# Sigmoid attention in groups of four units instead of two, with the PSUM banks dealt out anew

## The edit

The loop over units goes in groups of four: scores of four units, a projection if one is due, then mix of the four units before. The PSUM banks are dealt out as three pairs of score banks (two before), one accumulator (two before) and one projection bank (two before). The ring of sigmoids holds eight. Scores of unit u wait for the sigmoid of unit u - 3 (u - 2 before). Jobs sit at groups 1, 2 and 3 of a span of four (1, 3 and 5 of eight before). The values of the first batch, sixteen chunks, are projected into the six score banks, and VectorE and ScalarE take turns in emptying them; before, they went through the two projection banks and VectorE alone.

```diff
-    RING = 4
+    GROUP, SLOTS, RING = 4, 3, 8
     y_hi = m.sb("y_hi", [P, 2, BLK], F16)
     y_lo = m.sb("y_lo", [P, 2, BLK], F16)
     v = m.sb("v", [P, 2, CHUNKS, HEADS, D])
     sig = m.sb("sig", [P, RING, 2, BLK])
     accS = m.sb("accS", [P, 2, BLK])
-    ps_s = [m.ps(f"ps_s{i}", [P, 2, BLK]) for i in range(2)]
-    acc = [m.ps(f"acc{i}", [P, BLK]) for i in range(2)]
-    ps_p = [m.ps(f"ps_p{i}", [P, BLK]) for i in range(2)]
+    ps_s = [m.ps(f"ps_s{i}", [P, 2, BLK]) for i in range(SLOTS)]
+    acc = m.ps("acc", [P, BLK])
+    ps_p = m.ps("ps_p", [P, BLK])
     qk_mm, sig_ok, pv_mm, p_mm, p_read, o_read = map(m.sem, ("qk_mm", "sig_ok", "pv_mm", "p_mm", "p_read", "o_read"))
+    v0_mm, v0_read = m.sem("v0_mm"), [m.sem(f"v0_read_{engine}") for engine in ("dve", "act")]
+    FIRST = 2 * SLOTS
+
+    def first_bank(c):
+        return ps_s[c % FIRST // 2][:, c % 2, :]
     BLOCKS = BATCH * QB
     SPANS = BLOCKS * PAIRS
     UNITS = SPANS * CHUNKS
-    GROUPS = CHUNKS // 2
-    Y_AT, END_AT, V_AT = 1, 3, 5
-
-    y_done, v_done, jobs = {0: 1}, {c: c + 2 for c in range(CHUNKS)}, CHUNKS + 1
+    GROUPS = CHUNKS // GROUP
+    Y_AT, END_AT, V_AT = 1, 2, 3
...
             def bank():
-                if job >= 2:
-                    pe.wait_ge(p_read, job - 1)
-                return ps_p[job % 2]
+                if job >= 1:
+                    pe.wait_ge(p_read, job)
+                return ps_p
...
+            def first_v(c):
+                if c >= FIRST:
+                    pe.wait_ge(v0_read[c % 2], (c - FIRST) // 2 + 1)
+                rhs = w_v[:, :, :].rearrange("p a f -> p (a f)")
+                nc.tensor.matmul(first_bank(c), x_hi[:, c * P:(c + 1) * P], rhs, start=True, stop=False)
+                nc.tensor.matmul(first_bank(c), x_lo[:, c * P:(c + 1) * P], rhs, start=False, stop=True).then_inc(v0_mm, 1)
...
-                if u >= 2:
-                    pe.wait_ge(sig_ok, u - 1)
+                if u == 0:
+                    for reader in v0_read:
+                        pe.wait_ge(reader, CHUNKS // 2)
+                if u >= SLOTS:
+                    pe.wait_ge(sig_ok, u - SLOTS + 1)
...
-                        last = nc.tensor.matmul(ps_s[u % 2][:, h, :], xs[rows, t * P:(t + 1) * P], ys[rows, n % 2, :],
+                        last = nc.tensor.matmul(ps_s[u % SLOTS][:, h, :], xs[rows, t * P:(t + 1) * P], ys[rows, n % 2, :],
...
-                if j == 0 and hp == 0 and blk >= 2:
-                    pe.wait_ge(o_read, blk - 1)
+                if j == 0 and hp == 0 and blk >= 1:
+                    pe.wait_ge(o_read, blk)
                 for h in range(2):
-                    last = nc.tensor.matmul(acc[blk % 2][h * D:(h + 1) * D, :], v[:, b % 2, j, 2 * hp + h, :], sig[:, u % RING, h, :],
+                    last = nc.tensor.matmul(acc[h * D:(h + 1) * D, :], v[:, b % 2, j, 2 * hp + h, :], sig[:, u % RING, h, :],
...
             for c in range(CHUNKS):
-                project_v(c)
-                job += 1
+                first_v(c)
             for n in range(SPANS):
                 for g in range(GROUPS):
-                    u = n * CHUNKS + 2 * g
-                    scores(u)
-                    scores(u + 1)
+                    u = n * CHUNKS + GROUP * g
+                    for i in range(GROUP):
+                        scores(u + i)
...
-                    if u >= 2:
-                        mix(u - 2)
-                        mix(u - 1)
-            mix(UNITS - 2)
-            mix(UNITS - 1)
+                    if u >= GROUP:
+                        for i in range(GROUP):
+                            mix(u - GROUP + i)
+            for i in range(GROUP):
+                mix(UNITS - GROUP + i)
             turn_out(BLOCKS - 1)
...
             act.preload_act_table(ACT.Sigmoid)
+            for c in range(1, CHUNKS, 2):
+                act.wait_ge(v0_mm, c + 1)
+                nc.scalar.activation(v[:, 0, c, :, :].rearrange("p h f -> p (h f)"), first_bank(c), ACT.Copy,
+                                     scale=1.0 / (X_UP * M_UP)).then_inc(v0_read[1], 1)
             for u in range(UNITS):
                 act.wait_ge(qk_mm, u + 1)
                 if u >= RING:
                     act.wait_ge(pv_mm, u - RING + 1)
-                nc.scalar.activation(sig[:, u % RING, :, :], ps_s[u % 2][:, :, :], ACT.Sigmoid,
+                nc.scalar.activation(sig[:, u % RING, :, :], ps_s[u % SLOTS][:, :, :], ACT.Sigmoid,
...
-                nc.vector.tensor_copy(accS[:, blk % 2, :], acc[blk % 2][:, :]).then_inc(o_read, 1)
+                nc.vector.tensor_copy(accS[:, blk % 2, :], acc[:, :]).then_inc(o_read, 1)
...
             split_y(0)
             job += 1
-            for c in range(CHUNKS):
-                take_v(c)
-                job += 1
+            for c in range(0, CHUNKS, 2):
+                dve.wait_ge(v0_mm, c + 1)
+                nc.vector.tensor_scalar(v[:, 0, c, :, :].rearrange("p h f -> p (h f)"), first_bank(c),
+                                        1.0 / (X_UP * M_UP), None, ALU.mult).then_inc(v0_read[0], 1)
...
```

More of the change, by code:

```diff
@@ L1599, in sigmoid_attention @@
     UNITS = SPANS * CHUNKS
-    GROUPS = CHUNKS // 2
-    Y_AT, END_AT, V_AT = 1, 3, 5
-    y_done, v_done, jobs = {0: 1}, {c: c + 2 for c in range(CHUNKS)}, CHUNKS + 1
+    GROUPS = CHUNKS // GROUP
+    Y_AT, END_AT, V_AT = 1, 2, 3
+    y_done, v_done, jobs = {0: 1}, {}, 1
     for n in range(SPANS):
@@ L1663, in mix @@
                 pe.wait_ge(sig_ok, u + 1)
-                if n % (QB * PAIRS) == 0:
+                if n % (QB * PAIRS) == 0 and b >= 1:
                     pe.wait_ge(p_read, v_done[b * CHUNKS + j])
-                if j == 0 and hp == 0 and blk >= 2:
-                    pe.wait_ge(o_read, blk - 1)
+                if j == 0 and hp == 0 and blk >= 1:
+                    pe.wait_ge(o_read, blk)
                 for h in range(2):
-                    last = nc.tensor.matmul(acc[blk % 2][h * D:(h + 1) * D, :], v[:, b % 2, j, 2 * hp + h, :], sig[:, u % RING, h, :],
+                    last = nc.tensor.matmul(acc[h * D:(h + 1) * D, :], v[:, b % 2, j, 2 * hp + h, :], sig[:, u % RING, h, :],
                                             start=j == 0 and hp == 0, stop=j == CHUNKS - 1 and hp == PAIRS - 1)
@@ L1714, in split_y @@
                 dve.wait_ge(p_mm, job + 1)
-                nc.vector.tensor_scalar(y_hi[:, n % 2, :], ps_p[job % 2][:, :], Y_UP / (X_UP * M_UP), None, ALU.mult)
+                nc.vector.tensor_scalar(y_hi[:, n % 2, :], ps_p[:, :], Y_UP / (X_UP * M_UP), None, ALU.mult)
                 dve.drain()
-                nc.vector.scalar_tensor_tensor(y_lo[:, n % 2, :], ps_p[job % 2][:, :], Y_UP / (X_UP * M_UP), y_hi[:, n % 2, :],
+                nc.vector.scalar_tensor_tensor(y_lo[:, n % 2, :], ps_p[:, :], Y_UP / (X_UP * M_UP), y_hi[:, n % 2, :],
                                                ALU.mult, ALU.subtract).then_inc(p_read, 1)
@@ L1721, in take_v @@
                 dve.wait_ge(p_mm, job + 1)
-                nc.vector.tensor_scalar(v[:, t // CHUNKS % 2, t % CHUNKS, :, :].rearrange("p h f -> p (h f)"), ps_p[job % 2][:, :],
+                nc.vector.tensor_scalar(v[:, t // CHUNKS % 2, t % CHUNKS, :, :].rearrange("p h f -> p (h f)"), ps_p[:, :],
                                         1.0 / (X_UP * M_UP), None, ALU.mult).then_inc(p_read, 1)
@@ L1727, in take_out @@
                 tiles = resid[:, blk * (BLK // P):(blk + 1) * (BLK // P), :].rearrange("p t d -> p (t d)")
-                nc.vector.scalar_tensor_tensor(tiles, ps_p[job % 2][:, 0:BLK // 2], 0.0, tiles, ALU.max, ALU.add).then_inc(p_read, 1)
+                nc.vector.scalar_tensor_tensor(tiles, ps_p[:, 0:BLK // 2], 0.0, tiles, ALU.max, ALU.add).then_inc(p_read, 1)
             def evict(blk):
                 dve.wait_ge(pv_mm, (blk + 1) * PAIRS * CHUNKS)
-                nc.vector.tensor_copy(accS[:, blk % 2, :], acc[blk % 2][:, :]).then_inc(o_read, 1)
+                nc.vector.tensor_copy(accS[:, blk % 2, :], acc[:, :]).then_inc(o_read, 1)
             split_y(0)
             job += 1
-            for c in range(CHUNKS):
-                take_v(c)
-                job += 1
+            for c in range(0, CHUNKS, 2):
+                dve.wait_ge(v0_mm, c + 1)
+                nc.vector.tensor_scalar(v[:, 0, c, :, :].rearrange("p h f -> p (h f)"), first_bank(c),
+                                        1.0 / (X_UP * M_UP), None, ALU.mult).then_inc(v0_read[0], 1)
             for n in range(SPANS):
```

## The computation

```python
B, S, F, H = (4, 256, 64, 8)          # called with x of 4 x 2048 x 64, so s = 2048, f = 64, h = 8
b, s, f = q_input.shape               # q_input is the layer norm of the residual
h = Wq.shape[1] // f
q = (q_input.reshape(b * s, f) @ Wq).reshape(b, s, f, h)
k = (q_input.reshape(b * s, f) @ Wk).reshape(b, s, f, h)
v = (q_input.reshape(b * s, f) @ Wv).reshape(b, s, f, h)
qkt = jnp.einsum('bifh,bjfh->bijh', q, k)
attn = jax.nn.sigmoid(qkt * SCALE)    # no normalisation over j
wv = jnp.einsum('bijh,bjfh->bifh', attn, v)
out = jax.nn.relu(wv.reshape(b * s, f * h) @ Wo)
return out.reshape(b, s, f)
```

## Where the time went without the edit

| what | value |
|---|---|
| median of three runs | 2974.61 us (2973.55 to 2979.16) |
| the profiled execution, its own time | 2973.81 us |
| its span in the trace | 2971.8 us |
| PE busy in the span | 2515.9 us (85%) |
| ACT busy in the span | 1599.2 us (54%) |
| DVE busy in the span | 868.0 us (29%) |
| mean granted TensorE clock | 0.91 of full speed |
| mix, 4096 PE rows (line 1669) | 991.6 us busy |
| scores, 3 x 2048 PE rows (line 1656) | 393.9 + 388.4 + 388.4 us busy |
| sigmoid, 1024 ACT rows (line 1706) | 992.5 us busy |

### Its profile

The page is one execution under the profiler, slowest core; times in us unless marked ns, Lnnn a source line. Parts: engine busy times, 40 slices in busy tenths (PEclk is TensorE's granted clock), DMA queues, the critical chain, the costliest instruction groups (busy, mean ns, idle before and its releaser), DMA issues. The chain is left out here.

```text
span 2971.8 us, 39066 instructions
## 1 busy us (share of the span) xinstructions
PE 2515.9 (85%) x16063; PEld 1038.0 (35%) x16063; DVE 868.0 (29%) x1627; ACT 1599.2 (54%) x2214; POOL 101.2 (3%) x112
## 2 busy tenths in 40 slices
PE   5533746658499799999999999999999999999856
PEld 3323645547333323233233233233233233233222
DVE  5476767667423520000000000000000000000164
ACT  3548575663255455555555555555555555555422
POOL 5300000000100000000000000000000000000010
PEclk9767767678599899999999999999999999999978
DMA  4212101111000000000000000000000000000001
GB/s 48 28 40 57 30 29 30 29 30 58 8 0 0 13 1 1 1 1 1 1 1 1 1 1 1 1 1 1 1 1 1 1 1 1 1 1 1 4 0 28
DMA packets 54492, 33.66 MB, mean 11 GB/s; under 512 B 17934, under 2 KB 52470, under 8 KB 54070
## 3 DMA queue, kind: packets, MB, share of 16 engines
q1 hardware_dynamic: 51254, 26.32, 3.2%
q0 software_dynamic: 3072, 4.98, 1.5%
HBM read 26.83 MB, written 4.46 MB: 11 GB/s over the span
## 5 line engine op out<-in xcount | busy, mean ns | idle before, releaser
L1706 ACT ACTIVATE sigmoid_attention_sig<-sigmoid_attention_ps_s 128x1024 f32<-128x1024 f32 x1024 | 992.5, 1021 | 767.4 <-PE sigmoid_attention_ps_s L1656 767.4
L1669 PE MATMUL sigmoid_attention_acc<-sigmoid_attention_sig,sigmoid_attention_v 128*64 128x512 f32 x4096 | 991.6, 605 | 0.0
L1669 PEld LDWEIGHTS sigmoid_attention_acc<-sigmoid_attention_sig,sigmoid_attention_v 128*64 128x64 f32 x4096 | 248.3, 136 | 504.6 <-issue 342.2
L1656 PE MATMUL sigmoid_attention_ps_s<-sigmoid_attention_y_hi,sigmoid_attention_x_hi 64*128 64x512 f16 x2048 | 393.9, 381 | 0.6 <-ACT sigmoid_attention_sig L1706 0.5
L1656 PE MATMUL sigmoid_attention_ps_s<-sigmoid_attention_y_lo,sigmoid_attention_x_hi 64*128 64x512 f16 x2048 | 388.4, 376 | 0.0
L1656 PE MATMUL sigmoid_attention_ps_s<-sigmoid_attention_y_hi,sigmoid_attention_x_lo 64*128 64x512 f16 x2048 | 388.4, 376 | 0.0
L1656 PEld LDWEIGHTS sigmoid_attention_ps_s<-sigmoid_attention_y_hi,sigmoid_attention_x_hi 64*128 64x128 f16 x2048 | 99.0, 93 | 476.3 <-ACT sigmoid_attention_sig L1706 313.1
L1715 DVE TENSOR_SCALAR sigmoid_attention_y_hi<-sigmoid_attention_ps_p 128x512 f16<-128x512 f32 x64 | 44.3, 692 | 743.7 <-PE sigmoid_attention_ps_p L1631 743.7
L1722 DVE TENSOR_SCALAR sigmoid_attention_v<-sigmoid_attention_ps_p 128x512 f32<-128x512 f32 x64 | 43.8, 690 | 524.9 <-PE sigmoid_attention_ps_p L1637 524.5
L1656 PEld LDWEIGHTS sigmoid_attention_ps_s<-sigmoid_attention_y_hi,sigmoid_attention_x_lo 64*128 64x128 f16 x2048 | 99.7, 94 | 121.2
L1052 PE MATMUL state_space_layers_ps_s<-state_space_layers_u,tate_space_layers_turned 128*64 128x64 f32 x1024 | 47.3, 274 | 104.5 <-DVE state_space_layers_u L934 68.9
(11 more groups left out here) (387 smaller groups left out, 2454.9 us busy)
## 6 DMA issues: line engine op xcount, KB each, us to landing
state_space_layers_toep<-kernel_rows SPq DMA_DIRECT2D x32, 512.0 KB, 5.1
parked_resid<-all_resid SPq DMA_DIRECT2D x1, 2048.0 KB, 6.7
state_space_layers_u<-parked_resid SPq DMA_DIRECT2D x1, 2048.0 KB, 7.7
out_h<-end_turned SPq DMA_DIRECT2D x8, 256.0 KB, 3.1
embed_tokens_rows<-in_rows,embed_tokens_index POOLq DMA_INDIRECT x64, 3.6
expert_mixture_w<-in_L_ffn_W SPq DMA_DIRECT2D x6, 64.0 KB
state_space_layers_w_in<-in_L_attn_Wout SPq DMA_DIRECT2D x8, 32.0 KB, 4.0
tate_space_layers_b_left<-in_L_attn_bout SPq DMA_DIRECT2D x1, 256.0 KB, 4.8
```

The costliest lines, as they stand in the source:

```text
L1656: last = nc.tensor.matmul(ps_s[u % 2][:, h, :], xs[rows, t * P:(t + 1) * P], ys[rows, n % 2, :], start=part == 0, stop=part == 2)
L1669: last = nc.tensor.matmul(acc[blk % 2][h * D:(h + 1) * D, :], v[:, b % 2, j, 2 * hp + h, :], sig[:, u % RING, h, :], start=j == 0 and hp = ...
L1706: nc.scalar.activation(sig[:, u % RING, :, :], ps_s[u % 2][:, :, :], ACT.Sigmoid, scale=SCALE / (X_UP * Y_UP)).then_inc(sig_ok, 1)
```

## Expected

The prediction took TensorE to bound the attention, with the spacing of its matmuls as what can move. It summed 2974.6 - 67 - 4 + 20 = 2924 us and predicted 2922 us, range 2898 to 2946.

## Timing with the edit

Change in run time: -2.3%.

| kernel | median of the runs | ratio to before, 95% interval |
|---|---|---|
| before | 2976.74 us (2973.55 to 2979.16) | |
| after | 2910.79 us (2901.91 to 2912.16) | 0.9773 (0.9750 to 0.9795) |

The change makes the kernel faster by 2.3%, 65.9 us by the medians. The profiled execution took 2901.91 us (2973.81 before), with a span of 2899.3 us (2971.8 before); it is the lowest of its four runs. Before now has four runs, one more than in the table ahead of the prediction.

What follows compares the result with a forecast made beforehand.

Steps and rivals of the forecast that it cites:

- The turns: Attention loop, TensorE between scores and mix: about 0.26 us lost per group, 256 groups fewer, 67 us saved.
- The stall for the third pair of banks: Fourth unit's scores wait for the first unit's bank pair: 0.08 us a group, 20 us added in all.
- The prediction's way to the other side: Bank back too late for the weight load to run ahead: 0.35 us a group, 90 us, 2993 us; slower: chance 0.05.
- The first values: First batch's values projected through six banks instead of VectorE alone emptying them: some 4 us saved.
- Single accumulator and single projection bank: Attention loop: one bank each costs nothing, since a 6 us group leaves VectorE time for its 0.69 us instructions.

Runs made afterwards that it cites:

- the kernel that was 4.5% slower: The changed kernel with groups of one unit instead of four, jobs at groups 3, 7 and 11 of sixteen: 3107.06 us, ratio to before 1.0451.

## Afterwards

### Why the prediction was right, and which term failed

The main cause is shown: TensorE pays about 0.26 us each time it goes from scores (matmuls on 64 rows by 128 columns of the array) to mix (128 by 64) and back, and groups of four do that 256 times less. The attention loop became 65.6 us shorter, 256 x 0.256. With the groups put back to two units and everything else of the change kept, the kernel took 2976.2 us, ratio to before 0.9998 (0.9987 to 1.0009); with groups of one, 3107.06 us. From one unit a group to two, the attention loses 0.265 us for each round taken away, and from two to four 0.252 us.

**The turns, 67 us predicted, 65.6 us measured: right.** The prediction read 0.09 us from scores to mix, 0.15 from mix to scores and 0.02 on the first scores. The changed kernel has the same two: a step of 0.31 us instead of 0.22 from scores to mix, and 3.59 us for eight mix steps of 0.43, instead of 3.44. What the prediction could not tell is what in a turn costs, the new cut of the array or the change from fp16 to fp32. With every matmul of the loop on the whole 128 x 128 array, fp16 and fp32 still alternating, the turns cost nothing: the step from scores to mix was the plain 0.43 us of that kernel, and the next weights were loaded a whole step ahead. And from scores to a projection, both in fp16, a change of the cut alone took 0.31 us instead of 0.22. So it is the change of the array's cut that costs. At such a change the next weights are not loaded ahead: in the loops before and after, the load begins at most 0.01 us before its matmul. That the late load is itself the reason is not shown, since a load held back to 0.02 us before its matmul cost nothing elsewhere (next paragraph). The Trainium skill states in "TensorEngine Tiling (Array Packing)", section Tiling Modes: "Changing tiling mode (not just tile) drains the TensorE". The traces agree in that a change of the cut costs time, 0.09 and 0.15 us for the two directions here; the drain itself no trace shows.

**The stall for the third pair of banks, 20 us predicted: this step failed, it measured nothing.** The prediction said that the bank is free at 1.88 us and due at 1.95, that the slack of 0.07 us must carry a semaphore and a weight load, and that this costs 0.08 us a group. The first part held: the load began 1.93 us after the group's first scores. But this weight load of 0.10 us did not have to end before its matmul's turn came: it began 0.02 us ahead of the matmul, and the matmul kept its step of 0.22 us. The 77.2 us of idle time that the waits show there, from 1100 to 2700 us, are the load's, not the matmul's. That the hand-back is a real limit is shown by the same kernel with two pairs of banks instead of three: the bank comes back at 1.94 us, the third unit wants it at 1.30, and the kernel took 3141.07 us, ratio to before 1.0557. The prediction's way to the other side, a bank so late that the load can't run ahead, at 0.35 us a group, met its condition (0.02 us ahead instead of a whole step) and not its price.

**The first values, 4 us predicted: right, as far as the traces tell.** The first scores came 5.5 us sooner after the first projection, but at a granted clock of 1.00 instead of 0.75, which the prediction did not count. With six banks the clock fell too in two of four traces (0.83); there the gain on before is 3.9 us. With six banks at a granted clock of 1.00 a chunk took TensorE 0.43 us, as predicted. With two banks and VectorE alone put back, the attention took 6.2 us longer in the trace, again at a lower clock (0.76), while the whole kernel's time, 2908.8 us, did not resolve it.

**Single accumulator and single projection bank, nothing predicted: right.** In the waits of the loop there is no line where TensorE waits for VectorE, and the kernel with groups of two and single banks keeps the 3.27 us a group of before.

**The sum.** The prediction's terms gave 2924 us; it said 2922, with no term for the 2 us between. With the stall at nothing and the first values at 5.5 us it would have been 2974.6 - 67 - 5.5 = 2902 us, the time of the profiled execution (2901.91). The median is 2910.8, since the other three runs took 2910 to 2912. Those have no trace; over the seven traces of this study the start of the attention moves by 9.3 us, and the three that begin last have the lowest granted clock from 200 to 400 us, in the state-space stage (0.66, against 0.68 to 0.70). So this part of the difference is likely but not shown. The predicted 2922 us was 11 us too high, and that it was not further off is in part luck: the stall of 20 us that never came was nearly half made up for by these longer runs.

### What to carry to other kernels

Where matmuls of different cuts of the array alternate, count the changes of cut and read their price from start to start in the timeline: the busy share cannot show it, as PE was busy all the time before, after, and in the kernel that was 4.5% slower. Batch the work by cut as far as the PSUM banks allow, and check the bank that comes back last against the time at which it is wanted, since with two pairs instead of three the same grouping took 5.6% longer than the kernel before. An idle weight load is not yet a stall: look whether the matmul behind it kept its step.

### What the runs showed of the hardware

- A change between row-cut (64x128) and column-cut (128x64) matmuls costs 0.09 us one way and 0.15 us the other at a granted clock of 1.00, and from 64x128 to 128x128 within fp16 it costs 0.09 us (0.31 instead of 0.22). A change from fp16 to fp32 within one cut costs nothing that shows (0.43 us, the plain step).
- A weight load of 0.10 us that began only 0.02 us ahead of its matmul did not delay it: the step stayed at 0.22 us.
- A pair of score banks came back to TensorE 1.93 to 1.94 us after the unit's first matmul: 0.86 us to the sigmoid's start, about 1.03 us of sigmoid, and some 0.05 us for the rest.
